# A third landing wait in each tile's gathers, and a new order of the first weight loads

## The chip, the cores and the metric

One core of a Trainium2 chip runs the program. The metric is device time in microseconds (us) of one execution. In these pages TensorE is called PE, VectorE DVE, ScalarE ACT, GpSimd POOL, and SyncE SP, as in the profile.

## What is computed

A batch of 2048 samples has 40 categorical fields. Each field looks up a row of 64 floats in its own table. For every pair of fields (i, j) a bilinear form with its own 64x64 matrix gives one number, 780 in all, and a three-layer tower (796 to 512 to 256 to 1, with 16 dense inputs joined on) gives the output. All is float32.

```python
e = jnp.stack([tbl_0[ids[:, 0]], tbl_1[ids[:, 1]], ...
], axis=1)
p = inputs[:, rowidx]; q = inputs[:, colidx]
out = jnp.einsum('bie,fie,bif->bi', p, param, q)
h = jnp.concatenate([z, dense_ctx], axis=1)
h = jnp.maximum(h @ W_top1 + b_top1, 0.0)
h = jnp.maximum(h @ W_top2 + b_top2, 0.0)
y = h @ W_top3
```

## The kernel before

The batch goes in 4 chunks of 512 samples. Two neighbouring fields make a tile, so a chunk has 20 tiles; they are numbered through the whole program, tile = 20 x chunk + tile in the chunk, 0 to 79. Four tiles of the first chunk (4 to 7) come from small tables that are loaded whole and looked up with one-hot matrices on PE. The other 76 are gathered by GpSimd: for a tile 8 indirect DMAs (2 fields times 4 groups of 128 samples), each of which fetches 128 rows of 64 floats, 32 KB, into one of 14 slots of `rows`. Slots 0 to 7 belong to the first four tiles of even and odd chunks; the other tiles share six slots in rotation, so GpSimd waits there until PE has transposed the tile that had the slot six tiles earlier (`transposed`).

GpSimd issues in program order. Behind the fourth and behind the eighth gather of a tile it waits until all gathers so far of that tile have landed (`gathered[slot]`, line 487); only behind the fourth gather of the very first tile it does not.

PE transposes a tile's four 128x128 blocks (L701) when all 8 gathers have landed, ACT copies the result to `e_t`, and PE then makes the products: narrow ones, called units (L727), with one matrix per tile pair, and wide ones (L732) against the first four tiles. A chunk is a list of 200 such items. DVE multiplies each product with the other field's embedding, and PE adds up the DVE output over partitions (L750); of the wide products ACT does the sums. PE's own order is fixed: `TILE_AT` says ahead of which item of a chunk a tile's transposition stands, for example tiles 14 and 15 both at item 75, tile 10 at item 29. A tile that has not landed by then stops PE, and all that stands behind it, since PE takes its work in order.

The pair matrices come in pieces of 768 KB (`load(piece)` on SP) into three slots of `w`; a piece beyond the third waits until the products of the piece three before it are done (`t_ready`). Pieces 1 and 2, and the indices of the second chunk (`load_idx(1)`), are issued on SP once tile 0 has been transposed, the fifth transposition in PE's order. The pieces' first uses are at items 12 and 24 of the first chunk.

Of the kernel before, what the change touches and what calls it, by code (L numbers as in the profile page):

```python
# [20 lines left out]
BT = NB // P  # L21
# [5 lines left out]
FIXED = 4  # L27
# [13 lines left out]
W_SLOTS = 3  # L41
# [2 lines left out]
PROD_SLOTS = 12  # L44
WIDE_SLOTS = 4
REDUCE_LAG = 4

# [123 lines left out]
def through(n):  # L173

    return 2 * (n + 1)
# [74 lines left out]
def fixed_slot(c):  # L250
    return c % 2 * FIXED


def slot_of(tile):


    c, m = divmod(tile, TILES)
    if m < FIXED:
        return fixed_slot(c) + m, c // 2 + 1
    n = c * (TILES - FIXED) + m - FIXED - len(ONE_HOT)  # L260
    return 2 * FIXED + n % G_SLOTS, n // G_SLOTS + 1


def last_reader(c, m):

    return max(PLACE[c, kind, i] for kind, i in ORDERS[c]
               if (m in UNITS[i] or UNITS[i] == (m + 1, m + 1) if kind == "unit" else m == WIDES[i][0]))
# [3 lines left out]
T_NUMBER = {tile: n for n, tile in enumerate(TILE_ORDER)}  # L271
# [68 lines left out]
def bilinear_tower(nc, tables, idx, hot_ids, dense_t, weights, w1z, b1c, w2p, b2c, w3c, out):  # L340
    with ExitStack() as ctx:
# [6 lines left out]
        def sem(name):  # L348
            return ctx.enter_context(nc.semaphore(name))
# [36 lines left out]
        gathered = [sem(f"gathered{i}") for i in range(2 * FIXED + G_SLOTS)]  # L386
# [6 lines left out]
        transposed = sem("transposed")  # L393
# [22 lines left out]
        @block.sync  # L416
        def _(sp):
            def load(piece):
                slot = piece % W_SLOTS
                start, n, _ = PIECES[piece]  # L420
                sp.dma_start(w[:, slot, :n * P], weights[:, start * P:(start + n) * P]).then_inc(w_in[slot], 16)

            def load_idx(c):
                sp.dma_start(idx_now[:, c % 2, :], idx[:, c * IDX:c * IDX + IDX]).then_inc(idx_in, 16)

            def load_tables(i):

                for h in range(2):
                    table = tables[2 * ONE_HOT[i] + h].rearrange("(p j) e -> p (j e)", j=HOT_J)
                    for part in (slice(0, HOT_SPLIT), slice(HOT_SPLIT, HOT_P)):  # L430
                        sp.dma_start(z_t[part, 2 * i + h, :], table[part, :]).then_inc(hot_in[i], 16)

            load_idx(0)
            for i in range(2):
                load_tables(i)
            load(0)
            for i in range(2, len(ONE_HOT)):
                load_tables(i)

            sp.wait_ge(transposed, T_NUMBER[0] + 1)  # L440
            load_idx(1)
            for piece in range(1, W_SLOTS):
                load(piece)
            for piece in range(W_SLOTS, len(PIECES)):

                sp.wait_ge(t_ready, through(PIECES[piece - W_SLOTS][2]))
                load(piece)
                if piece == MLP_BEHIND:
                    for dst, src in ((b1[:, :], b1c), (b2[:, :], b2c), (w3[:, :], w3c), (w2[:, :, :], w2p),
                                     (w1[:, :], w1z)):  # L450
                        sp.dma_start(dst, src).then_inc(mlp_in, 16)
                for c in range(2, CHUNKS):
                    if piece == IDX_BEHIND[c]:

                        sp.wait_ge(transposed, (c - 1) * TILES)
                        load_idx(c)

        @block.gpsimd
        def _(pool):
            nc.gpsimd.memset(ident[:, :], 0.0).then_inc(consts, 1)  # L460
            pool.wait_ge(consts, 1)
            nc.gpsimd.affine_select(out=ident[:, :], in_=ident[:, :], compare_op=ALU.not_equal, fill=1.0,
                                    base=0, pattern=[[-1, P]], channel_multiplier=1).then_inc(consts, 1)
            nc.gpsimd.iota(first_row[:, :], [[1, 1]], base=0, channel_multiplier=HOT_J).then_inc(rows_known, 1)
            pool.wait_ge(idx_in, 16)
            for tile in GATHERED:
                c, m = divmod(tile, TILES)
                slot, use = slot_of(tile)
                if c > 0 and m == 0:
                    pool.wait_ge(idx_in, 16 * (c + 1))  # L470
                if m < FIXED and use > 1:

                    pool.wait_ge(t_free, through(PLACE[c - 2, "wide", NW - 1]))
                elif use > 1:

                    last = max(t for t in GATHERED if t < tile and slot_of(t)[0] == slot)
                    pool.wait_ge(transposed, T_NUMBER[last] + 1)
                for f in range(2):
                    for t in range(BT):
                        col = (m * 2 + f) * BT + t  # L480
                        nc.gpsimd.indirect_dma_start(  # L481
                            out=rows[:, slot, t, E * f:E * f + E], out_offset=None, in_=tables[m * 2 + f],
                            in_offset=bass.IndirectOffsetOnAxis(ap=idx_now[:, c % 2, col:col + 1], axis=0),
                        ).then_inc(gathered[slot], 16)
                    if c > 0 or m > 0 or f > 0:

                        pool.wait_ge(gathered[slot], 16 * BT * (f + 1 + 2 * (use - 1)))

        @block.scalar
        def _(act):  # L490
# [5 lines left out]
            def prepare(tile):  # L496
                c, m = divmod(tile, TILES)
                act.wait_ge(transposed, T_NUMBER[tile] + 1)
                if c > 0:

                    act.wait_ge(t_free, through(last_reader(c - 1, m)))
                nc.scalar.activation(e_t[:, m, :], ring[:, BANKS["tile", tile][0], :], ACT.Copy).then_inc(e_ready, 1)  # L502
# [8 lines left out]
            def copy_z(c, t):  # L511
                slot = z_slot(c, t)
                act.wait_ge(summed, c * GROUPS + Z_FIRST[t + 1])
                nc.scalar.activation(z_t[:, slot, :], z_ps[:, :], ACT.Copy).then_inc(z_copied, 1)  # L514
                if t == DENSE_TILE:
                    act.wait_ge(z_copied, Z_NUMBER[c, t] + 1)
                    for part, row in enumerate(DENSE_AT):
                        act.dma_start(z_t[row:row + DENSE_PART, slot, :],
                                      dense_t[DENSE_PART * part:DENSE_PART * part + DENSE_PART,
                                              c * NB:c * NB + NB]).then_inc(dense_in, 16)  # L520
# [39 lines left out]
            for n in range(ALL_ITEMS + max(GROUP_LAG) + 1):  # L560
                for tile in TILES_AT.get(n, ()):
                    prepare(tile)
                if n == NI:
                    act.wait_ge(mlp_in, 5 * 16)
                if n in STEPS_AT:
                    finish_step(*STEPS_AT[n])
                if n in TURNS_AT and n < ALL_ITEMS:
                    copy_half(TURNS_AT[n])
                for c, t in Z_ORDER:
                    if t < ZS and group_at(c * GROUPS + Z_FIRST[t + 1] - 1) == n:  # L570
                        copy_z(c, t)
                done = n - REDUCE_LAG
                if 0 <= done < ALL_ITEMS and ITEMS[done][1] == "wide":
                    c, _, v = ITEMS[done]
                    if not reduced_by_vector(c, v):
                        reduce(c, v)
# [334 lines left out]
```

## Time and profile before

| what | value |
|---|---|
| runs before, median of 3 (lowest to highest) | 1261.84 us (1255.45 to 1263.28) |
| the profiled execution's own time | 1258.36 us |
| its span, first to last instruction | 1256.5 us |
| PE busy | 1220.9 us (97% of the span) |
| DVE busy | 1048.9 us (83%) |
| ACT busy | 931.0 us (74%) |
| GpSimd busy | 577.8 us (46%), 608 gathers of 949 ns on average |
| mean granted clock | 0.993 |

The span is the time that the rows further down share among them; the profiled execution's own time is 1.9 us longer. It lies 3.5 us below the median of the three runs, and inside their spread of 7.8 us. A busy PE is not PE at its peak, since the ends of matmuls are modelled.

### The profile page before, as it was taken

The page shows a single profiled execution, that of the slowest core. Times are in us where ns is not written, and L with a number is a line of the kernel's source. Part 1 is how long each engine was busy: PE and PEld are TensorE (multiplying, and loading weights), DVE is VectorE, ACT ScalarE, POOL GpSimd, SP SyncE. Part 2 cuts the span into 40 slices and gives each one's busy share as a digit, 9 for nine tenths or more (in the row PEclk, how much of TensorE's full clock was granted, in tenths as well). Part 3 has the DMA queues.
Part 4 walks back from the last instruction along what each step waited for, and adds up shares of the span by engine and source line. Part 5 has one row for each costly group of instructions (what it writes and reads, how often), then busy time and mean ns, then how long its engine had stood idle before and what let it go on. Part 6 is the DMA issues. An engine that isn't in the chain of part 4 may idle for free.

```text
span 1256.5 us, 22961 instructions
## 1 busy us (share of the span) xinstructions
PE 1220.9 (97%) x6064; PEld 484.1 (39%) x6064; DVE 1048.9 (83%) x1704; ACT 931.0 (74%) x7177; POOL 577.8 (46%) x615
## 2 busy tenths in 40 slices
PE   6789999999989999999999999999999999999999
PEld 3233434334333433433444333433443334333333
DVE  5769999999968887888997798789999788888980
ACT  0059988867476987888947888788858788788861
POOL 5555455555555555555535555555505555100000
PEclk9989999999989999999999999999999999999999
DMA  6311422132212221222212221222212122111100
GB/s 174 96 46 46 144 72 71 46 94 64 71 46 73 66 76 45 71 71 64 70 48 61 72 73 50 65 72 73 62 54 70 48 69 70 41 51 44 44 2 0
DMA packets 33195, 80.84 MB, mean 64 GB/s; under 512 B 11772, under 2 KB 12284, under 8 KB 32936
## 3 DMA queue, kind: packets, MB, share of 16 engines
q1 hardware_dynamic: 12320, 57.17, 14.1%
q0 software_dynamic: 19456, 19.96, 7.7%
q10 hardware_dynamic: 1288, 2.24, 0.7%
q8 instruction: 48, 0.79, 0.3%
q14 instruction: 83, 0.68, 0.2%
HBM read 79.32 MB, written 0.01 MB: 63 GB/s over the span
## 4 chain that ended last, share of the span: by engine, by line
PE 68%; POOL 13%; DMA 9%; issue 8%; ACT 1%; DVE 1%; another core or an unknown queue 0%; POOLq 0%; DVEq 0%
PE ring L727 28%; PE z_ps L750 14%; PE ring L732 13%; POOL rows L481 13%; DMA rows<-tbl,idx_now 9%; PE ring L756 7%; PE ring L760 2%; PE ring L701 2%; ACT wide_prod L541 1%; PE ring L763 1%; DVE prod L606 0%; DMA idx_now<-idx 0%; DVE wide_prod L619 0%; PE ring L708 0%
## 5 line engine op out<-in xcount | busy, mean ns | idle before, releaser
L541 ACT ACTIVATE wide_prod<-wide_prod 128x64 f32<-128x64 f32 x3520 | 841.8, 242 | 48.5 <-DVE wide_prod L619 35.4
L481 POOL DMA_INDIRECT rows<-tbl,idx_now x608 | 577.0, 949 | 496.9 <-DMA rows<-tbl,idx_now 302.6
L606 DVE TENSOR_TENSOR prod<-ring,e_t 128x512 f32<-128x512 f32 x1008 | 633.0, 683 | 117.4 <-PE ring L727 79.2
L541 ACT ACTIVATION_READ_ACCUMULATOR wide_prod<-wide_prod 128x1 f32 x3520 | 664.6, 189 | 5.8 <-issue 5.2
L727 PE MATMUL ring<-e_t,w 64*128 64x512 f32 x2176 | 563.7, 609 | 5.4 <-ACT e_t L502 3.9
L619 DVE TENSOR_TENSOR wide_prod<-ring,rows 128x512 f32<-128x512 f32 x512 | 328.2, 683 | 26.9 <-PE ring L732 18.4
L727 PEld LDWEIGHTS ring<-e_t,w 64*128 64x128 f32 x2176 | 220.0, 187 | 285.5 <-issue 191.2
L732 PE MATMUL ring<-w,e_t 64*128 64x512 f32 x1024 | 284.8, 604 | 3.9 <-DVE wide_prod L619 2.6
L750 PE MATMUL z_ps<-prod,strip 128*32 128x512 f32 x2096 | 255.6, 602 | 0.0
L732 PEld LDWEIGHTS ring<-w,e_t 64*128 64x128 f32 x1024 | 105.5, 186 | 138.9 <-issue 87.5
L502 ACT ACTIVATE e_t<-ring 128x512 f32<-128x512 f32 x80 | 45.4, 593 | 129.0 <-PE ring L701 83.5
L750 PEld LDWEIGHTS z_ps<-prod,strip 128*32 128x32 f32 x2096 | 55.2, 109 | 180.6 <-issue 122.2
L756 PE MATMUL ring<-z_t,w 128*128 128x512 f32 x224 | 99.8, 598 | 0.2 <-DVE prod L606 0.2
L603 DVE TENSOR_TENSOR prod<-ring,e_t 64x512 f32<-64x512 f32 x80 | 54.8, 685 | 13.8 <-PE ring L727 11.6
L756 PEld LDWEIGHTS ring<-z_t,w 128*128 128x128 f32 x224 | 41.4, 190 | 57.0 <-issue 49.9
L701 PE MATMUL ring<-ident,rows 128*128 128x128 f32 x304 | 45.7, 286 | 13.2 <-DMA rows<-tbl,idx_now 13.2
L550 ACT ACTIVATE h<-ring,b 128x512 f32<-128x512 f32 x16 | 11.0, 688 | 59.5 <-PE ring L756 59.5
L701 PEld LDWEIGHTS ring<-ident,rows 128*128 128x128 f32 x304 | 32.8, 143 | 54.4 <-issue 40.2
L514 ACT ACTIVATE z_t<-z_ps 128x512 f32<-128x512 f32 x20 | 11.9, 595 | 54.2 <-PE z_ps L750 51.7
L630 DVE TENSOR_REDUCE z_b<-wide_prod 128x16 f32<-128x1024 f32 x36 | 43.5, 1210 | 0.0
L690 PE MATMUL ring<-wide_prod,z_t 125*64 125x512 f32 x128 | 30.0, 621 | 10.8 <-DVE wide_prod L647 10.8
L647 DVE TENSOR_SCALAR wide_prod<-h,first_row_f 125x512 f32<-125x512 int32 x48 | 20.7, 497 | 11.6 <-DMA z_t<-tbl 8.4
(23 smaller groups left out, 93.7 us busy)
## 6 DMA issues: line engine op xcount, KB each, us to landing
w<-weights SPq DMA_DIRECT2D x64, 768.0 KB
rows<-tbl,idx_now POOLq DMA_INDIRECT x608
w<-weights SPq DMA_DIRECT2D x4, 512.0 KB
z_t<-tbl SPq DMA_DIRECT2D x8, 224.0 KB
w<-w1z SPq DMA_DIRECT2D x1, 1792.0 KB
h<-hot_ids ACTq DMA_DIRECT2D x6, 256.0 KB
z_t<-hot_ids ACTq DMA_DIRECT2D x2, 256.0 KB
w<-w2p SPq DMA_DIRECT2D x1, 512.0 KB
```

The costliest lines, as they stand in the source:

```text
L481: nc.gpsimd.indirect_dma_start(out=rows[:, slot, t, E * f:E * f + E], out_offset=None, in_=tables[m * 2 + f], in_offset=bass.IndirectOffse ...
L502: nc.scalar.activation(e_t[:, m, :], ring[:, BANKS["tile", tile][0], :], ACT.Copy).then_inc(e_ready, 1)
L541: last = nc.scalar.activation(products, products, ACT.Copy, accum_out=z_b[:, h, t, col:col + 1])
L603: nc.vector.tensor_tensor(dst[half, 0, :], ring[half, bank, :], e_t[half, m - 1 + j, :], ALU.mult).then_inc(t_free, 1)
L606: nc.vector.tensor_tensor(dst[:, j, :], ring[:, bank, :], e_t[:, k, :], ALU.mult).then_inc(t_free, 1)
L619: nc.vector.tensor_tensor(dst[:, j, :, :], src[:, bank, :, :], rows[:, fixed_slot(c):fixed_slot(c) + FIXED, t, :], ALU.mult).then_inc(t_fr ...
L630: nc.vector.tensor_reduce(z_b[:, h, t, first:first + WIDE_PAIRS], wide_prod[:, (c * NW + v) % WIDE_SLOTS, :, :].rearrange("p j (i f) -> p ...
L701: last = nc.tensor.transpose(dst[:, P * t:P * t + P], rows[:, slot, t, :], ident[:, :])
L727: nc.tensor.matmul(dst, w[field, slot, P * o:P * o + P], e_t[field, m - 1 if diagonal and b == 0 else m, :], start=True, stop=True).then_i ...
L732: nc.tensor.matmul(dst, e_t[field, m, P * t:P * t + P], w[field, slot, P * o:P * o + FIXED * P], start=True, stop=True).then_inc(t_ready, 1)
L750: last = nc.tensor.matmul(z_ps[32 * col:32 * col + 32, :], strip[:, 30 - 2 * r:62 - 2 * r], prod[:, (c * NU + UNIT_PLACE[c][u]) % PROD_SLO ...
L756: return nc.tensor.matmul(dst, w1[:, t * H1 + P * h:t * H1 + P * h + P], z_t[:, Z_NUMBER[c, t] % Z_SLOTS, :], start=start, stop=stop)
```

## The change

From tile 32 on (the second chunk's tile 12, counted from 0) GpSimd waits for landing behind the third, the sixth and the eighth gather of a tile, instead of behind the fourth and the eighth. There are 48 such tiles. Tiles before that keep their two waits. On SP, piece 1 is issued once the 8 gathers of tile 0 have landed, instead of after tile 0's transposition; piece 2 and then the indices of the second chunk are issued after tile 3's transposition, the eighth.

```diff
+WELL_AHEAD = 32
...
+def landed_behind(tile):
+
+    return (BT, 2 * BT) if tile < WELL_AHEAD else (3, 6, 8)
...
-            sp.wait_ge(transposed, T_NUMBER[0] + 1)
+            sp.wait_ge(gathered[fixed_slot(0)], 16 * 2 * BT)
+            load(1)
+            sp.wait_ge(transposed, T_NUMBER[FIXED - 1] + 1)
+            load(2)
             load_idx(1)
-            for piece in range(1, W_SLOTS):
-                load(piece)
...
-                    if c > 0 or m > 0 or f > 0:
-
-                        pool.wait_ge(gathered[slot], 16 * BT * (f + 1 + 2 * (use - 1)))
+                        issued = f * BT + t + 1
+                        if issued in landed_behind(tile) and (c > 0 or m > 0 or f > 0):
+
+                            pool.wait_ge(gathered[slot], 16 * (issued + 2 * BT * (use - 1)))
```

GpSimd's row of instructions around the start of tile 32, before. A row with a wait is the first gather behind it; `gathered9` and `gathered10` count the landings in the slots of tiles 31 and 32, `transposed` frees the slot:

```order
L481 DMA rows<-tbl,idx_now 128x64 [waits gathered9]
L481 DMA rows<-tbl,idx_now 128x64 x3
L481 DMA rows<-tbl,idx_now 128x64 [waits transposed,gathered9]
L481 DMA rows<-tbl,idx_now 128x64 x3
L481 DMA rows<-tbl,idx_now 128x64 [waits gathered10]
L481 DMA rows<-tbl,idx_now 128x64 x3
```

The same place now:

```order
L489 DMA rows<-tbl,idx_now 128x64 [waits gathered9]
L489 DMA rows<-tbl,idx_now 128x64 x3
L489 DMA rows<-tbl,idx_now 128x64 [waits transposed,gathered9]
L489 DMA rows<-tbl,idx_now 128x64 x2
L489 DMA rows<-tbl,idx_now 128x64 [waits gathered10]
L489 DMA rows<-tbl,idx_now 128x64 x2
L489 DMA rows<-tbl,idx_now 128x64 [waits gathered10]
L489 DMA rows<-tbl,idx_now 128x64
L489 DMA rows<-tbl,idx_now 128x64 [waits transposed,gathered10]
```

Tile 31 still comes in fours; tile 32 comes in threes and a pair, with one landing wait more, and so does every tile after it.

SP's row behind the table loads, before:

```order
L431 DMA z_t<-tbl 112x512
L431 DMA z_t<-tbl 13x512
L424 DMA idx_now<-idx 128x160 [waits transposed]
L421 DMA w<-weights 128x1536 x2
L421 DMA w<-weights 128x1536 [waits t_ready] x4
L451 DMA b<-b1c 128x4
```

And now:

```order
L438 DMA z_t<-tbl 112x512
L438 DMA z_t<-tbl 13x512
L428 DMA w<-weights 128x1536 [waits gathered0]
L428 DMA w<-weights 128x1536 [waits transposed]
L431 DMA idx_now<-idx 128x160
L428 DMA w<-weights 128x1536 [waits t_ready] x4
```

The two weight pieces that stood together behind one wait now stand behind a wait each, and the index load has moved behind both. On PE, DVE and ACT no instruction moves.

## Rows read from the trace of the kernel before

**Rows 1.** The page: the chain that ended last, shares of the span by engine.
```profile
PE 68%; POOL 13%; DMA 9%; issue 8%; ACT 1%; DVE 1%; another core or an unknown queue 0%; POOLq 0%; DVEq 0%
```

**Rows 2.** Busy time by stretch: stretch and length, then each engine, PE's clock, DMA.
```profile
140.00:365.00 225.00, 218.77 (x1194) 85.67 (x1187) 203.09 (x330) 168.21 (x1299) 125.16 (x134) 0.99 0.25 69
365.00:1256.00 891.00, 888.65 (x4392) 351.35 (x4391) 737.38 (x1184) 696.48 (x5380) 377.22 (x400) 1.00 0.20 57
```

**Rows 3.** Timeline of PE: two transpositions that waited; start, length, work, idle before.
```profile
64.92 1.11 PE L701 MATMUL ring<-ident,rows 128*128 128x128 f32 x4 [7.38 <-DMA rows<-tbl,idx_now]
...
364.72 1.11 PE L701 MATMUL ring<-ident,rows 128*128 128x128 f32 x4 [5.77 <-DMA rows<-tbl,idx_now]
```

**Rows 4.** Timeline of GpSimd from tile 32 on: single gathers and the idle before each.
```profile
391.91 0.94 POOL L481 DMA_INDIRECT rows<-tbl,idx_now  x1 [0.31 <-issue]
...
397.20 0.94 POOL L481 DMA_INDIRECT rows<-tbl,idx_now  x1 [1.85 <-DMA rows<-tbl,idx_now]
...
983.58 0.94 POOL L481 DMA_INDIRECT rows<-tbl,idx_now  x1 [1.62 <-DMA rows<-tbl,idx_now]
984.82 0.95 POOL L481 DMA_INDIRECT rows<-tbl,idx_now  x1 [0.30 <-issue]
...
1070.73 0.94 POOL L481 DMA_INDIRECT rows<-tbl,idx_now  x1 [1.71 <-DMA rows<-tbl,idx_now]
```

**Rows 5.** Waits of GpSimd from 365 us on: total us, times, longest.
```profile
POOL rows L481 <- DMA rows<-tbl,idx_now: 191.8, 93, 4.1
...
POOL rows L481 <- PE ring L701: 44.1, 3, 27.4
```

**Rows 6.** Timeline of GpSimd: the gathers at the ends of tiles 49, 55, 69, 70 and 75.
```profile
630.11 0.94 POOL L481 DMA_INDIRECT rows<-tbl,idx_now  x1 [0.30 <-issue]
645.87 0.94 POOL L481 DMA_INDIRECT rows<-tbl,idx_now  x1 [14.82 <-PE ring L701]
...
727.40 0.94 POOL L481 DMA_INDIRECT rows<-tbl,idx_now  x1 [1.70 <-DMA rows<-tbl,idx_now]
...
912.61 0.95 POOL L481 DMA_INDIRECT rows<-tbl,idx_now  x1 [0.31 <-issue]
941.00 0.94 POOL L481 DMA_INDIRECT rows<-tbl,idx_now  x1 [27.44 <-PE ring L701]
...
956.49 0.94 POOL L481 DMA_INDIRECT rows<-tbl,idx_now  x1 [3.31 <-DMA rows<-tbl,idx_now]
...
1024.22 0.94 POOL L481 DMA_INDIRECT rows<-tbl,idx_now  x1 [2.98 <-DMA rows<-tbl,idx_now]
```

**Rows 7.** Timeline of PE: transpositions of tiles 8, 54 and 55, 70, 74 and 75.
```profile
86.05 0.66 PE L701 MATMUL ring<-ident,rows 128*128 128x128 f32 x4
...
746.85 1.09 PE L701 MATMUL ring<-ident,rows 128*128 128x128 f32 x8
...
968.94 0.66 PE L701 MATMUL ring<-ident,rows 128*128 128x128 f32 x4
...
1039.88 1.09 PE L701 MATMUL ring<-ident,rows 128*128 128x128 f32 x8
```

**Rows 8.** Timeline of GpSimd in the head: waits behind tile 0 and in tile 3.
```profile
21.55 1.09 POOL L481 DMA_INDIRECT rows<-tbl,idx_now  x1 [5.78 <-DMA rows<-tbl,idx_now]
...
58.75 0.94 POOL L481 DMA_INDIRECT rows<-tbl,idx_now  x1 [4.59 <-DMA rows<-tbl,idx_now]
...
65.14 0.94 POOL L481 DMA_INDIRECT rows<-tbl,idx_now  x1 [1.71 <-DMA rows<-tbl,idx_now]
```

**Rows 9.** Busy time by stretch in the head, columns as in group 2.
```profile
20.00:30.00 10.00, 9.31 (x44) 4.73 (x41) 7.37 (x18) 1.05 (x2) 5.58 (x5) 1.00 0.11 28
...
50.00:62.00 12.00, 6.12 (x32) 2.65 (x28) 8.01 (x13) 1.68 (x3) 5.88 (x7) 1.00 0.66 220
```

**Rows 10.** Waits of GpSimd from 65 to 365 us.
```profile
POOL rows L481 <- DMA rows<-tbl,idx_now: 95.3, 45, 6.5
```

## The prediction

> **What bounds the kernel now.** I read the chain first: PE 68%, GpSimd 13%, landings 9% [rows 1]. Its pieces in order of time show where: up to 364.7 us the chain is gathers and landing waits, from there on almost only PE. The stretches say the same. From 140 to 365 us PE is busy 218.8 of 225 us; from 365 us to the end 888.65 of 891 [rows 2]. Twice PE stands still at a transposition because a tile has not landed: 7.38 us at tile 3 and 5.77 us at tile 29 [rows 3]. So the kernel has two regimes. Before 365 us GpSimd's stream of gathers sets the time; after it PE does, with gathers running ahead, and a wait on GpSimd costs nothing until a tile comes late.
>
> How far ahead? GpSimd was held twice by a slot that PE had not yet freed, 14.82 us ahead of tile 50 and 27.44 us ahead of tile 70 [rows 6]. These are cushions. Smaller ones lie between a tile's landing and its transposition: tile 55 landed by 727.40 us, when GpSimd went on, and was transposed as the second of the pair at 746.85, so at about 747.3: 19.9 us. Tile 70: landed by 956.49, transposed at 968.94: 12.5 us. Tile 75: landed by 1024.22, transposed at about 1040.4: 16.2 us [rows 6, 7].
>
> **The change part by part. The third wait.** Between two gathers of one burst GpSimd stands still 0.30 us; at a landing wait 1.62 us at the least [rows 4]. Over the 93 landing waits from the one inside tile 32 (1.85 us, at 397.20) to the one inside tile 79 (1.71 us, at 1070.73), the two slot waits left out, the median is 1.80 us [rows 4]. The group of 365 us and later has 191.8 us in 93 waits, a mean of 2.06 us [rows 5], since a weight piece that is on the DMA engines at that moment makes some of them longer, up to 4.1. A tile from 32 on now has three waits instead of two: a wait takes the place of one issue gap. Call the extra e. It is 1.80 - 0.30 = 1.50 us by the median, 1.62 - 0.30 = 1.32 by the shortest wait, 2.06 - 0.30 = 1.76 by the mean. I take the median: there are no more weight pieces than before to be hit, and the wait behind three or two gathers is for one gather's landing as much as the one behind four.
>
> What is queued behind it: all later gathers, and through them PE's transpositions. Tile 49's last gather started at 630.11 us; it would have let GpSimd go on at 630.11 + 0.94 + 1.80 = 632.85 [rows 4, 6]. With 18 tiles (32 to 49) that is 632.85 + 18e. At e = 1.50 it is 659.9, later than the 645.87 at which the slot came free, so the first cushion is used up and the wait of 14.82 us is gone. From there:
> - Tile 55: 727.40 - 645.87 = 81.53 us and 6 tiles later, 714.4 + 24e. At 1.50 it is 750.4, against 747.3: PE stands still 3.1 us.
> - Tile 70 begins after 912.61 + 0.94 + 1.80 - 645.87 = 269.48 us and 20 tiles, at 902.3 + 38e = 959.3, later than 941.00: the second cushion is gone too. Its landing is 956.49 - 941.00 = 15.49 us and e later, 917.8 + 39e = 976.3, against 968.94: 7.4 us.
> - Tile 75: 1024.22 - 941.00 = 83.22 us and 6 tiles after the start of tile 70, 985.55 + 44e = 1051.55, against 1040.4: 11.15 us.
>
> These don't add up; each is PE's whole lateness so far, and the largest stands: 44e - 54.85. It is 3.2 us at e = 1.32, 11.2 at 1.50, 22.6 at 1.76, and nothing below 1.25. After tile 75 the gaps are wide again. Nothing on PE's side can be gained after 365 us, as PE is busy there all but 2.4 us [rows 2].
>
> A rule of the Trainium skill speaks against the edit: "DMA: Bandwidth & Descriptors", section Rules for kernel authors, says for overlap to issue a DMA early and wait on its semaphore late, so that its fixed cost is covered. The third wait does the opposite; by the rows this is free where a cushion covers it and costs e where none does.
>
> **The head.** Piece 1 goes out at about 21.5 us, when tile 0 has landed [rows 8]. DMA is busy only 11% between 20 and 30 us, against 66% between 50 and 62 us [rows 9], where pieces 1, 2 and 3 went. The next landing wait comes after four gathers of 0.94 + 0.30 us, past 26 us; three pieces in some 10 us make about 3 us for one, so piece 1 is through by then, and I cost it at nothing. The wait inside tile 3, 4.59 us beside those pieces, should come down to the 1.71 of its neighbour: 2.88 us earlier [rows 8]. So PE's stall of 7.38 us becomes about 4.5. But piece 2 then goes out behind tile 3's transposition, at about 63 us, together with piece 3, whose wait has long been met, and both meet the first four gathers of tile 8, which start at 62.3. That wait gets about the same 2.88 us. GpSimd's stream is back where it was, and at tile 29, the stall that ends this regime, PE's 5.77 us become 8.65: the gain is given back. So 0, with -2.9 if the pieces fall between two waits and +2.9 if one more wait is hit. Piece 2 is needed behind tile 8's transposition, at about 86 us [rows 7], 20 us later; the moved index load serves only the second chunk. The cover for both is wide.
>
> **The sum.** 1258.36 (the profiled execution) + 11.2 + 0 = 1269.5 us. The median of the runs stands 3.5 us higher, which would give 1273. Against that, a stall of PE lets DVE and ACT catch up, so a little of it comes back. I say 1270.
>
> **The rivals.**
> 1. *The cushions hold.* If a wait behind two or three gathers is shorter than behind four, e is below 1.25 and PE never waits: 1258.4, or 1262 by the median. For it: the shortest wait gives 1.32, close to this point. Against it: 93 waits lie above that.
> 2. *Faster: the head closes both stalls.* The 45 landing waits from 65 to 365 us take 95.3 us [rows 10]; at 1.75 each they would take 78.8, so 16.5 us lie in hits by weight pieces. The new phase between pieces and gathers deals these hits anew. If GpSimd reaches tile 29 at least 5.8 us earlier, both stalls can vanish, up to 7.38 + 5.77 = 13.15 us, and with e at 1.32 about 1248. It decides only if nearly all hits miss; against it, PE, which paces the pieces, moves as well.
> 3. *More: every wait at the mean or above.* With three waits in a tile a piece finds one more often. At e = 1.76 PE is 22.6 us late: 1281. The Trainium skill, "DMA: Bandwidth & Descriptors", section Anatomy of one DMA, gives a DMA from GpSimd about 2.0 us fixed and bytes/436e3; for 32 KB that is 2.08 us, an estimate which, taken as the idle time of a landing wait, would put e at 1.78 and PE's lateness at 23.5. The trace's median of 1.80 us is below it [rows 4].
>
> **How the numbers follow.** A measurement of this kernel tells about 1% from no change, 12.6 us. My forecast, that GpSimd falls behind and PE ends 3 to 20 us late, gets 0.70; the cushions hold 0.14; faster 0.07; more 0.09. The forecast crosses 1% at e = 1.53, just above the value I took, so I split it 0.40 below and 0.30 above. Slower by over 1%: 0.30 + 0.09 = 0.39. Within 1%: 0.40 + 0.14 = 0.54. Faster: 0.07. The range goes from 1257 (no late tile and a little from the head) to 1283 (e at the mean, and the median's 3.5 us less a little); it leaves out most of the faster case and the worst of the slow one.
>
> **What the changed profile would show.** Three landing waits a tile from tile 32 on, 144 of them where there were 96, each near 1.8 us. The idle of 14.82 and 27.44 us at slots gone. New stalls of PE at transpositions on landings, near items 75 of the third and fourth chunk and at the fourth chunk's tile 10, which are 11 us together. In the head the wait inside tile 3 near 1.7 us, PE's first stall near 4.5 us, and the stall at tile 29 larger, not smaller. I would be wrong if waits behind three gathers were clearly shorter than behind four, or if PE had no stall after 400 us although GpSimd's last wait inside a tile, at 1070.73 us now, came the 48e - 38.7 = 33 us later that the same working gives.

## The result and the profile after

The changed kernel takes 1278.79 us (median of 9 runs, 1271.44 to 1281.64), the kernel before 1260.78 us on the same chip (10 runs, 1255.45 to 1263.28): a ratio of 1.0142, 95% interval 1.0118 to 1.0166. The forecast was 1270 us, in a range of 1257 to 1283. So it became slower, by more than the value I took and within its bounds. The profiled execution took 1277.11 us, 18.75 more than the one before, with a span of 1275.3 us. Medians and ratios here and below leave out runs that took over 1.5% longer than the fastest of their kernel: one each of one_early and two_behind, and in both cases the run that was profiled.

The chain of the changed kernel:

```profile
PE 39%; POOL 25%; DMA 20%; issue 15%; DVE 1%; POOLq 0%; ACT 0%; DVEq 0%
```

Against 68% PE, 13% POOL and 9% DMA [rows 1], gathers and their landings have taken over the part that was PE's. Busy time by stretch, columns as in group 2 of before:

```profile
140.00:365.00 225.00, 219.08 (x1180) 86.49 (x1178) 199.87 (x325) 165.27 (x1273) 126.40 (x135) 0.99 0.25 69
365.00:1275.00 910.00, 883.13 (x4386) 344.10 (x4382) 736.85 (x1184) 690.19 (x5371) 375.32 (x398) 0.99 0.20 56
```

After 365 us PE now stands still 26.9 of 910 us; it was 2.35 of 891 [rows 2]. Something else is easy to pass over. Counted from the start of tile 29's transposition to the end, so that both hold the same 4392 matmuls (the first row is the kernel before):

```profile
364.72:1256.54 891.82, 888.93 (x4392) 351.63 (x4392) 737.38 (x1184) 696.48 (x5380) 377.28 (x400) 1.00 0.20 57
362.26:1275.31 913.05, 885.87 (x4392) 345.66 (x4392) 736.85 (x1184) 691.78 (x5380) 377.23 (x400) 0.99 0.20 55
```

PE is busy for 3.1 us less with the same matmuls. The timeline of PE shows where it stands still, all but one stall of 0.29 us:

```profile
61.40 0.78 PE L710 MATMUL ring<-ident,rows 128*128 128x128 f32 x4 [4.09 <-DMA rows<-tbl,idx_now]
...
362.26 1.11 PE L710 MATMUL ring<-ident,rows 128*128 128x128 f32 x4 [5.70 <-DMA rows<-tbl,idx_now]
...
449.84 0.66 PE L710 MATMUL ring<-ident,rows 128*128 128x128 f32 x4 [3.12 <-DMA rows<-tbl,idx_now]
...
665.09 1.11 PE L710 MATMUL ring<-ident,rows 128*128 128x128 f32 x4 [6.75 <-DMA rows<-tbl,idx_now]
...
755.04 1.11 PE L710 MATMUL ring<-ident,rows 128*128 128x128 f32 x4 [4.65 <-DMA rows<-tbl,idx_now]
...
968.46 1.12 PE L710 MATMUL ring<-ident,rows 128*128 128x128 f32 x4 [5.48 <-DMA rows<-tbl,idx_now]
...
1058.28 0.96 PE L710 MATMUL ring<-ident,rows 128*128 128x128 f32 x4 [4.67 <-DMA rows<-tbl,idx_now]
```

The first two answer to [rows 3]: tiles 3 and 29. The other five are new, at tiles 35, 49, 55, 69 and 75, and with the 0.29 they are 24.96 us. At tile 29 PE was 2.46 us earlier than before (362.26 against 364.72), at the end 18.75 later: 21.2 us were lost in between, 3.7 less than the stalls. PE made these up while it worked.

The first gathers of tiles 32, 50, 70 and 76, and the one behind the last wait inside a tile, on GpSimd:

```profile
388.12 0.94 POOL L489 DMA_INDIRECT rows<-tbl,idx_now  x1 [1.72 <-DMA rows<-tbl,idx_now]
...
665.30 0.94 POOL L489 DMA_INDIRECT rows<-tbl,idx_now  x1 [1.76 <-DMA rows<-tbl,idx_now]
...
968.68 0.94 POOL L489 DMA_INDIRECT rows<-tbl,idx_now  x1 [1.80 <-DMA rows<-tbl,idx_now]
...
1058.49 0.94 POOL L489 DMA_INDIRECT rows<-tbl,idx_now  x1 [2.50 <-DMA rows<-tbl,idx_now]
...
1115.27 0.94 POOL L489 DMA_INDIRECT rows<-tbl,idx_now  x1 [1.63 <-DMA rows<-tbl,idx_now]
```

At tiles 50 and 70 the idle of 14.82 and 27.44 us at slots [rows 6] has become ordinary landing waits of 1.76 and 1.80: both cushions are used up. GpSimd's waits from 365 us on (total us, times, longest):

```profile
POOL rows L489 <- DMA rows<-tbl,idx_now: 292.3, 142, 4.5
```

There were 93 with a sum of 191.8 [rows 5]; the mean is still 2.06.

### The profile page after: what moved, and what is told of

Same layout as the page of the kernel before. It is cut to its first block, busy times and chain, and to the rows that moved or that the text cites. A ratio compares the mean times of both kernels' runs of the same rounds, so it can differ in the third digit from the quotient of the medians.

```text
span 1275.3 us, 22961 instructions
## 1 busy us (share of the span) xinstructions
PE 1219.3 (96%) x6064; PEld 478.9 (38%) x6064; DVE 1048.1 (82%) x1704; ACT 926.0 (73%) x7177; POOL 577.5 (45%) x615
## 4 chain that ended last, share of the span: by engine, by line
PE 39%; POOL 25%; DMA 20%; issue 15%; DVE 1%; POOLq 0%; ACT 0%; DVEq 0%
POOL rows L489 25%; DMA rows<-tbl,idx_now 20%; PE ring L736 15%; PE z_ps L759 7%; PE ring L741 7%; PE ring L765 6%; PE ring L769 2%; PE ring L710 1%; PE ring L772 0%; DVE wide_prod L628 0%; DMA idx_now<-idx 0%; DVE prod L615 0%; PE ring L717 0%; POOLq L485 0%; ACT h L564 0%
## 5 line engine op out<-in xcount | busy, mean ns | idle before, releaser
L736 PEld LDWEIGHTS ring<-e_t,w 64*128 64x128 f32 x2176 | 216.2, 189 | 285.3 <-issue 203.3
L741 PE MATMUL ring<-w,e_t 64*128 64x512 f32 x1024 | 280.8, 604 | 3.6 <-DVE wide_prod L628 2.9
```

The source lines that it names most:

```text
L736: nc.tensor.matmul(dst, w[field, slot, P * o:P * o + P], e_t[field, m - 1 if diagonal and b == 0 else m, :], start=True, stop=True).then_i ...
L741: nc.tensor.matmul(dst, e_t[field, m, P * t:P * t + P], w[field, slot, P * o:P * o + FIXED * P], start=True, stop=True).then_inc(t_ready, 1)
```

## The experiments

Each kernel is an edit of the kernel before or of the changed one, and runs beside the kernel before, whose median was 1265.64 us for the first four runs, 1258.36 for the next four (after_small to one_all), 1258.46 for five_three, two_behind and three_where_ahead, and 1258.1 for pause. What varies between sets of runs is larger than some effects here, so ratios are taken within a set.

### The third wait without the head (third_alone)

```diff
+    return (BT, 2 * BT) if tile < WELL_AHEAD else (3, 6, 8)
```

SP's loads stay as before.

> Three landing waits a tile from tile 32 on, the first weight loads in the order of before. Theory (GpSimd falls behind; PE's lateness is 44e - 54.85 at tile 75 of the fourth chunk, e measured at 1.72 us in the changed kernel): PE about 20.8 us late, so 1279 to 1282 us, 1 to 3 us slower than both changes together, since the head gave 2.5 us back there. Rival (the new order of the head loads is what costs): within 1% of before, under 1270 us.

Measured: 1278.68 us (4 runs), ratio 1.0092, interval 1.0064 to 1.0120. The third wait makes the kernel slower by itself. The ratio is nearer to 1 than that of the whole change, but the two come from different sets of runs, and their intervals just overlap.

### The head without the third wait (head_alone)

```diff
+    return BT, 2 * BT
...
+            sp.wait_ge(gathered[fixed_slot(0)], 16 * 2 * BT)
+            load(1)
+            sp.wait_ge(transposed, T_NUMBER[FIXED - 1] + 1)
+            load(2)
             load_idx(1)
```

> Only the first weight loads in the new order, two landing waits a tile throughout. Theory: GpSimd's stream reaches tile 29 about 2.5 us earlier, as in the changed kernel, and no tile comes late after 365 us: 2 to 3 us faster than before, hardly to be measured. Rival (my prediction's step: the 2.9 us won inside tile 3 are given back at tile 8): 0. Second rival (the head order costs): 10 us slower or more.

Measured: 1264.37 us (12 runs), 0.9993, interval 0.9973 to 1.0013: no effect that can be measured. PE's stall at tile 3 fell to 2.64 us in its trace, and the one at tile 29 turned into one of 2.94 us at tile 30.

### The third wait only where GpSimd waits for a slot anyway (third_56_69)

```diff
+    return (3, 6, 8) if 56 <= tile < 70 else (BT, 2 * BT)
```

> The third wait in tiles 56 to 69 only, head as before. Theory (cushions): 14 tiles by 1.72 us are 24.1 us, just under the 25.65 us between the end of tile 69's gathers and the freeing of tile 70's slot at 941.00, so PE is not late: as before within 2 us; the idle time of 27.44 us ahead of tile 70 shrinks to 2 to 5 us. Rival (every third wait costs PE something in itself): 14/48 of the 18 us, 5 us slower.

Measured: 1258.75 us (6 runs), 0.9948, interval 0.9931 to 0.9965: faster by 6.9 us. My working had no way to make any kernel with more waits faster. GpSimd's waits for PE in its trace (total, times, longest), and the transpositions of tiles 54 with 55, and of tile 70:

```profile
POOL rows L488 <- PE ring L709: 17.6, 2, 15.9
```

```profile
750.52 1.09 PE L709 MATMUL ring<-ident,rows 128*128 128x128 f32 x8
...
969.68 0.65 PE L709 MATMUL ring<-ident,rows 128*128 128x128 f32 x4
```

The wait of 27.44 us ahead of tile 70 is gone without a loss, as it should be. But between the two transpositions PE takes 219.16 us where it took 222.09 [rows 7]: 2.9 us less, although it waited for no gather before either. What differs in between is only that gathers come in runs of three, three and two instead of four and four, spread over the time that GpSimd stood at the slot. Other traces agree. Over the same stretch, in which none of them has a stall on a landing, PE takes 219.2 to 219.5 us in the three kernels with threes and a pair there (this one, after_small and three_where_ahead), and 222.1 to 224.4 us in four with fours (before, before_small, head_alone, third_early). The last two belong to the same set of runs as this one; but they are also 5 to 6 us longer between tiles 29 and 55, where all three have fours (2.9 us of it a stall in head_alone), so they say little on the size. The rest of the 6.9 us I can't place.

### The third wait only in the first regime (third_early)

```diff
+    return (3, 6, 8) if tile < WELL_AHEAD else (BT, 2 * BT)
```

> The third wait in the tiles below 32 only, two waits from 32 on, head as before. Theory (before 365 us GpSimd's stream sets the time, no cushion): 26 added waits up to tile 29 by 1.72 us move tile 29's landing and PE 45 us later, less what PE's own pace has of slack: 1295 to 1305 us. Rival (a wait costs the same wherever it stands, 18/48 us each): 28 by 0.38, about 11 us, 1270 us.

Measured: 1309.43 us (2 runs), 1.0350, interval 1.0315 to 1.0384. The largest stalls of PE in its timeline:

```profile
72.64 1.11 PE L709 MATMUL ring<-ident,rows 128*128 128x128 f32 x4 [9.43 <-DMA rows<-tbl,idx_now]
...
367.82 1.12 PE L709 MATMUL ring<-ident,rows 128*128 128x128 f32 x4 [13.44 <-DMA rows<-tbl,idx_now]
381.88 1.11 PE L709 MATMUL ring<-ident,rows 128*128 128x128 f32 x4 [12.94 <-DMA rows<-tbl,idx_now]
```

Where GpSimd sets the time, no cushion takes up the wait: 28 gathered tiles below tile 32 cost 43.8 us (1309.43 less 1265.64), 1.56 us a tile, about the extra of one wait.

### Smaller weight pieces, under the changed kernel and the one before (after_small, before_small)

```diff
                 start, n, _ = PIECES[piece]
+                n = n // 4 if piece >= 17 else n
```

> The changed kernel, but every weight piece from the second chunk's first on carries only a quarter of its columns, so three quarters of those weights are stale. Theory (e was 1.72 and not 1.45 us because weight pieces on the DMA engines lengthen landing waits, and a third wait a tile is hit more often): the mean landing wait from tile 32 on falls from 2.06 to about 1.8 us, e to about 1.45, and with fewer hits in the other waits too GpSimd stays ahead of PE: one stall of PE after 400 us or none, 1254 to 1260 us. Rival (the length of a landing wait has nothing to do with the weight pieces): mean wait 2.05 us, PE late as before this edit, 1277 us.

> The kernel before with the same quarter pieces from the second chunk on (three quarters of those weights stale). Both theories: PE sets the time after 365 us and never waits for weights, so 1256 to 1261 us. Theory of hits: mean landing wait from tile 32 on falls from 2.06 to about 1.8 us and the idle time ahead of tiles 50 and 70 grows by some 8 and 18 us. Rival: the waits stay at 2.06 us.

In both kernels the loads from piece 17 on leave out three quarters of the weights; all else is as it was.

Measured: after_small 1245.95 us (2 runs), 0.9897, interval 0.9855 to 0.9940; before_small 1255.16 us (8 runs), 0.9964, interval 0.9941 to 0.9987. Busy time from tile 29's transposition to the end, in after_small and in before_small, and the waits of GpSimd in after_small from 365 us on:

```profile
361.45:1244.41 882.96, 880.75 (x4392) 346.44 (x4392) 736.20 (x1184) 691.66 (x5380) 377.22 (x400) 1.00 0.12 27
```

```profile
363.45:1254.27 890.82, 888.33 (x4392) 348.86 (x4392) 736.54 (x1184) 697.25 (x5380) 377.20 (x400) 1.00 0.12 26
```

```profile
POOL rows L490 <- DMA rows<-tbl,idx_now: 257.6, 141, 3.5
```

With a quarter of the bytes the mean wait is 1.83 us instead of 2.06 (in before_small 170.0 us in 94 waits, 1.81), and PE has no stall behind tile 29: the same three waits a tile now fit into the cushions. And then the changed kernel is not slower but faster, by 9.2 us against before_small, on the same chip with the same traffic. The two traces are 9.9 us apart; 2.0 us of this lie ahead of tile 29's transposition, where only the head differs, and 7.9 us behind it (882.96 against 890.82). That is what the shorter runs of gathers are worth where GpSimd is not late, 0.16 us for each of 48 tiles.

### Longer runs of gathers (one_early, one_all, five_three)

If short runs help PE, what do longer ones do? They take waits away from GpSimd, and that alone I had counted on when I expected a gain. One wait a tile, behind the eighth gather, for the tiles below 32 or for all, with the new head:

```diff
+    return (2 * BT,) if tile < WELL_AHEAD else (BT, 2 * BT)
```

```diff
+    return (2 * BT,)
```

> One landing wait a tile (behind the eighth gather) below tile 32, two from 32 on, head loads in the new order. Theory (GpSimd's stream sets the time before 365 us): some 26 waits fewer, 1.45 to 1.7 us each, bring tile 29's landing 38 us forward, so PE's stall of 5.8 us there goes and most of the 7.4 us at tile 3: 1246 to 1250 us, about 11 us faster than before. Rival (eight gathers in flight land later and give it back): within 3 us of before.

> One landing wait a tile throughout, head loads in the new order. Theory: after 365 us PE sets the time, so nothing is won beyond the kernel with one wait in the early tiles only: 1246 to 1250 us, with longer idle time of GpSimd at slots. Rival (each wait costs in itself): another 10 to 18 us less.

Measured: one_early 1373.16 us (5 runs), 1.0881, interval 1.0830 to 1.0932; one_all 1623.75 us (4 runs), 1.2895, interval 1.2849 to 1.2942. The gain of about 11 us that I had expected of the first turned into a loss of 115. One run of eight gathers in one_all (92.04 to 101.7 us), a row for each gather from the second on, in 1.25 us:

```profile
93.20:94.50 1.30, 1.30 (x4) 1.26 (x5) 0.43 (x1) 1.30 (x12) 0.94 (x1) 0.50 0.63 227
94.50:95.70 1.20, 1.20 (x4) 0.33 (x2) 0.00 (x0) 1.20 (x12) 0.94 (x1) 0.50 0.92 381
95.70:97.00 1.30, 1.23 (x3) 0.00 (x0) 0.00 (x0) 1.14 (x10) 0.94 (x1) 0.50 0.16 46
97.00:98.20 1.20, 0.00 (x0) 0.00 (x0) 0.00 (x0) 0.63 (x4) 0.94 (x1) 0.50 0.14 27
98.20:99.50 1.30, 0.14 (x1) 0.14 (x1) 0.88 (x2) 0.57 (x4) 0.94 (x1) 0.50 0.11 25
99.50:100.70 1.20, 1.20 (x3) 0.86 (x4) 1.20 (x2) 0.32 (x3) 0.94 (x1) 0.50 0.16 27
100.70:102.00 1.30, 1.30 (x4) 0.32 (x2) 1.30 (x3) 0.33 (x2) 0.94 (x1) 0.50 0.15 25
```

The fourth column with a count in brackets is ACT: 12 instructions in each of the first two stretches, then 10, 4, 4, 3, 2. The granted clock reads 0.50, the lower of its two levels (1.2 GHz), in all of them, so it isn't what changes within the run. The run is typical: counted in the 1.25 us from each gather's start, over tiles 8 to 79, ACT starts 7.2, 6.8, 6.9, 5.7, 4.5, 3.3, 2.6 and 2.0 instructions in the mean, from the first gather of a tile to the eighth; in the kernel before, over tiles 32 to 79, it is 8.1 to 9.4 at every place. Over 20 us, with GpSimd gathering and, later in the same kernel, with GpSimd held by a slot:

```profile
100.00:120.00 20.00, 13.27 (x25) 5.66 (x24) 10.07 (x15) 13.13 (x94) 12.77 (x15) 0.50 0.12 23
400.00:420.00 20.00, 20.00 (x118) 8.00 (x116) 18.00 (x30) 12.69 (x99) 0.00 (x0) 1.00 0.22 67
```

The same first stretch in the kernel before:

```profile
100.00:120.00 20.00, 17.91 (x68) 7.12 (x69) 19.10 (x29) 20.00 (x163) 10.86 (x12) 1.00 0.21 59
```

PE works on 25 matmuls instead of 68, DVE on 15 operations instead of 29, ACT on 94 instead of 163, and GpSimd on 15 gathers instead of 12. A part of PE's 25 is the clock, 0.50 here against 1.00, after PE had been busy for only 9.08 of the 13.2 us from 80.0 to 93.2; but PE also stands idle for 6.7 of the 20 us. Where GpSimd stands still, PE's 20 us are full, at 2.4 GHz. Nor is ACT slow only as a follower of PE and DVE. The largest of ACT's waits in one_all, and the same line of before:

```profile
ACT wide_prod L550 <- issue: 188.2, 381, 1.2
```

```profile
ACT wide_prod L541 <- issue: 13.6, 39, 0.6
```

This is time ahead of its sums in which ACT waited for nothing that the profile shows. For DVE and PE it isn't shown that they are slowed directly: the largest waits of DVE in one_all are for something that the profile can't name (150.6 us) and for PE (131.4 us), and the largest of PE for DVE (71.5 us).

The same number of waits as before, only with runs of five and three instead of four and four, from tile 32 on with the old head:

```diff
+    return (BT, 2 * BT) if tile < WELL_AHEAD else (5, 8)
```

> Two landing waits a tile as before, but from tile 32 on behind the fifth and the eighth gather, head as before. Lateness theory alone (only the number of waits counts): no change, within 3 us of before. Theory of runs (a run of more than three or four gathers without a landing wait slows ACT, DVE and PE; in the kernel with one wait a tile ACT falls from about 5 to 3.6 instructions a us at the fifth gather of a run and to 2 from the sixth on): 48 tiles with one gather beyond the fourth, 0.3 to 1 us each, 15 to 50 us slower than before.

Measured: 1273.32 us (4 runs), 1.0121, interval 1.0097 to 1.0145.

```profile
365.00:1270.00 905.00, 898.64 (x4392) 353.65 (x4392) 736.95 (x1184) 697.98 (x5380) 377.26 (x400) 1.00 0.20 56
```

PE is busy for 898.64 us with the matmuls that took 888.93, and no transposition after tile 29 waits for a landing. The granted clock is 1.00, so the effect is there without the lower clock. For ACT it sits at the fifth gather: counted as above, over tiles 32 to 79, ACT starts 7.7, 8.3, 9.5, 9.1 and 4.9 instructions from the first gather to the fifth, and 8.6 to 9.6 at the three behind the wait. Since the number of waits is that of before, it is the length of the run that counts. So one gather more in a run costs about what the whole change does, by another way: PE itself is slower, and steadily so.

### Waits two gathers late (two_behind)

Is it the run, or the number of gathers in flight? From tile 32 on GpSimd waits behind each gather from the third to the seventh for the one two before it, behind the eighth for all, with three semaphores a slot and the old head:

```diff
...
+                        elif issued > 2 and tile >= WELL_AHEAD:
+                            which = (issued - 2,)
+                        for n in which:
+                            landed(pool, slot, use, n)
...
```

> From tile 32 on GpSimd waits behind each gather from the third to the seventh for the landing of the gather two before it, and behind the eighth for all; three semaphores a slot instead of one; tiles below 32 and the head as before. Theory A (what slows the other engines is a run of gathers issued back to back, however few are in flight): as bad as one wait a tile, 1400 us or more. Theory B (what slows them is the number of gathers issued and not yet landed): at most two are open, GpSimd needs about 12 us a tile, nothing is late and PE runs freely, 1245 to 1260 us.

Measured: 1430.67 us (3 runs), 1.1376, interval 1.1340 to 1.1412. Gathers of GpSimd, the first four of a tile:

```profile
567.83 0.94 POOL L495 DMA_INDIRECT rows<-tbl,idx_now  x1 [2.33 <-issue]
569.08 0.94 POOL L495 DMA_INDIRECT rows<-tbl,idx_now  x1 [0.30 <-issue]
570.33 0.94 POOL L495 DMA_INDIRECT rows<-tbl,idx_now  x1 [0.30 <-issue]
571.57 0.94 POOL L495 DMA_INDIRECT rows<-tbl,idx_now  x1 [0.30 <-issue]
```

A wait for a gather two back is mostly free, 0.30 us as between any two; in 32 of the 48 tiles no idle time inside the eight is above 0.6 us. So at most three are in flight, but nothing breaks the run of eight, and the kernel is slow. A bound of this size on the gathers in flight is not what helps.

### A pause without a landing wait (pause)

Does a wait help by what it waits for, or by the time in which GpSimd issues nothing? From tile 32 on the wait behind the fourth gather is replaced by other work of about its length, with the old head:

```diff
...
+                    if tile >= 32 and f == 0:
+                        for _ in range(3):
+                            if pauses:
+                                pool.wait_ge(cleared, pauses)
+                            nc.gpsimd.memset(spare[:, :], 0.0).then_inc(cleared, 1)
+                            pauses += 1
+                    elif c > 0 or m > 0 or f > 0:
...
```

> The kernel before, but from tile 32 on the landing wait behind the fourth gather is replaced by three small clears of a spare tile on GpSimd, one behind the other, about 1.5 to 2 us in all; the landing wait behind the eighth stays. Theory A (any stretch of some 1.7 us in which GpSimd issues no gather lets the other engines go on): as the kernel before, 1250 to 1270 us. Theory B (only a wait at a landing ends a run, so these are runs of eight): as bad as one wait a tile or as waits for the gather two before, 1400 us or more.

Measured: 1260.46 us (10 runs), 1.0006, interval 0.9993 to 1.0019. GpSimd around one pause:

```profile
500.82 0.94 POOL L484 DMA_INDIRECT rows<-tbl,idx_now  x1 [0.30 <-issue]
501.75 1.44 POOL L492 MEMSET spare<- 128x400 f32 x3
503.34 0.95 POOL L484 DMA_INDIRECT rows<-tbl,idx_now  x1 [0.15 <-issue]
```

Without any landing wait inside the tile, 1.6 us between two gathers are enough. Without the memsets this would be, from tile 32 on, the run of eight of one_all. What the waits do for the other engines, a gap in issue does.

### Three waits where GpSimd is ahead (three_where_ahead)

```diff
+    return (3, 6, 8) if 36 <= tile < 44 or 56 <= tile < 70 or tile >= 76 else (BT, 2 * BT)
```

With the new head.

> Landing waits behind the third, sixth and eighth gather only where GpSimd is well ahead of PE (tiles 36 to 43, 56 to 69 and 76 to 79, 26 tiles), behind the fourth and eighth elsewhere, head loads in the new order. Theory (lateness costs nothing inside a cushion, and shorter runs speed PE by about 0.22 us a tile, as seen where the third wait stood in tiles 56 to 69): 5 to 8 us faster than before, no stall of PE after 400 us. Rival (no gain from shorter runs): 0 to 2.5 us faster.

Measured: 1248.59 us (8 runs), 0.9938, interval 0.9916 to 0.9961: faster than both kernels, though not beyond the interval of third_56_69. Busy time from tile 29's transposition to the end, and GpSimd's waits for PE over the whole span:

```profile
362.42:1246.99 884.57, 882.08 (x4392) 344.96 (x4392) 736.62 (x1184) 693.70 (x5380) 377.23 (x400) 1.00 0.21 57
```

```profile
POOL rows L489 <- PE ring L710: 1.7, 1, 1.7
```

PE is busy for 882.08 us with what took 888.93, and the stretch is 7.3 us shorter, 0.28 us for each of 26 tiles; another 2.3 us lie ahead of it. GpSimd's idle of 44.1 us at slots [rows 5] has been spent on waits, and no transposition after tile 29 waits for a landing.

## Why the prediction was right, and where it was wrong

**The mechanism held.** GpSimd fell behind by an extra e a tile, used up both cushions, and PE then stood still at tiles 55 and 75, as named; at the third place named, tile 70, it came one tile earlier, at 69. That PE would also wait at tiles 35 and 49 I had not worked out, but the latenesses don't add up, and the last one stands.

**The step that missed its size: e.** I took the median, 1.50 us, with the reason that there are no more weight pieces to hit the waits. From the starts of tiles 32 and 76, and 2.54 us that GpSimd was early at tile 32 (its start of 390.66 before is the start of its second gather, 391.91, less 0.94 and 0.31 [rows 4]), e is (1058.49 + 2.54 - 985.55) / 44 = 1.72 us. That is my figure by the mean, 1.76, nearly. By 44e - 54.85 PE is then 20.8 us late instead of 11.2, less the 2.5 of the head 18.3; at tile 75 it was 17.9 (1058.28 against the second half of the pair of [rows 7], at about 1040.4), and at the end 18.75. The working was sound and one term in it wrong.

Why the mean? In the records of the DMA queue that SP issues on, transfers overlap 23 of the 93 waits before and 39 of the 142 now. Those waits last 2.71 and 2.75 us in the mean, the others 1.85 and 1.80, with medians of 1.75 and 1.73. What lies above 1.75 is 191.8 - 93 x 1.75 = 29 us before [rows 5] and 292.3 - 142 x 1.75 = 44 now: the same pieces hit more waits, as the waits fill more of the time. So the prediction's reason for the median, that there are no more pieces to hit the waits, was beside the point. The mean of all waits stayed at 2.06, so the extra wait costs 2.06 - 0.30. after_small shows it from the other side: smaller pieces, mean wait 1.83, no stall. This is my third rival; the measured median of 1278.79 lies near its 1281.

The Trainium skill, "DMA: Bandwidth & Descriptors", section Anatomy of one DMA, by which I had estimated e at 1.78, would have given the better sum. Taken as the idle time of a wait, as I did, the rows agree with its fixed cost of about 2.0 us only as a mean: the median of the waits that no piece hits is 1.73 us here.

**The head.** PE's first stall is 4.09 us, near my 4.5. Tile 8 gave it back as I said: GpSimd took 15.49 us for it instead of 12.73. But by tile 30 GpSimd was 2.46 us ahead again (362.48 against 364.94), which I had not forecast: the stall at tile 29 is 5.70 us, not 8.65, and 2.5 us of gain were kept. By head_alone the net effect is zero within 0.27%, which is 3 us, so zero was a fair value; whether 0 or -2.5 is right these runs can't tell.

**The step that failed: "Nothing on PE's side can be gained after 365 us, as PE is busy there all but 2.4 us".** I took a busy engine for one at its peak. third_56_69 (0.9948), after_small and three_where_ahead (0.9938) gained there, with PE's busy time from tile 29 on falling from 888.93 us to 886.61, 880.75 and 882.08 for the same 4392 matmuls. The other kernels with fours from tile 32 on have 888.33 us (before_small) to 894.38 (third_early), and five_three has 898.64. In the changed kernel this gain existed, since PE made up 3.7 us and was busy for 3.1 less, but GpSimd's late landings set the time and it could only shorten the waiting. That the forecast of the time still held owes something to this, as PE's gain is hidden wherever the gathers are late. So the change does two opposite things: shorter runs of gathers let the other engines go faster, and the extra waits make the gathers late. Spread over all 48 tiles, the second wins; on tiles where GpSimd has time to spare, the first.

**Not settled.** What a long run of gathers takes away from the other engines, and whether PE and DVE lose by themselves or only by waiting for ACT and each other. ACT's idle time has no releaser that the profile shows; bytes moved are no more than before (23 GB/s against 59 in the same 20 us), and the instruction queues moved the same 131 packets in before and one_all, against 381 such waits of ACT. Which shared resource it is, no run here separates.

## What to carry to other kernels

Price a wait by the mean of the waits that are there, not the median, when other transfers lengthen some of them: more waits find them more often. Before calling a wait a pure cost, ask what it stops: here a landing wait is also the pause that lets the other engines run, and by the runs of this kernel a run of indirect DMAs of GpSimd should be broken up about every three or four, where GpSimd is ahead. A PE row that is full is no proof that PE can't be faster; compare its busy time for the same matmuls, in stretches that hold the same count of them.

## What was not expected of the hardware

While GpSimd issues indirect DMAs back to back, PE, DVE and ACT get less done, from about the fifth on: runs of eight on all tiles cost 29% (a part of it by PE's lower granted clock, 0.89 over the span against 0.99), of five and three from tile 32 on 1.2%, at the full clock, and runs of three, three and two bring 0.16 to 0.28 us a tile over four and four. A break of 1.6 us is enough, with memsets or with a wait.

The Trainium skill, "DMA: Bandwidth & Descriptors", section Rules for kernel authors, says to wait late on a DMA that was issued early. Taken to its end in one_all and two_behind, that rule was the slowest thing tried, 1.2895 and 1.1376; for this kernel the measurement decides against it, for a reason that has to do with the issuing and not with the waiting.
